# Decoder layer on one core: cross-attention's first scores and the spreadings moved in front of the value product, value projection grouped by rows

**Profiler page.** The page is one execution under the profiler, slowest core; times in us unless marked ns, Lnnn a source line. Parts: engine busy times, 40 slices in busy tenths (PEclk is TensorE's granted clock), DMA queues, the critical chain, the costliest instruction groups (busy, mean ns, idle before and its releaser), DMA issues.

```text
span 2224.2 us, 35272 instructions
## 1 busy us (share of the span) xinstructions
PE 1628.9 (73%) x9612; PEld 1082.5 (49%) x9612; DVE 1490.7 (67%) x3681; ACT 1468.7 (66%) x3672; POOL 326.8 (15%) x1060
## 2 busy tenths in 40 slices
PE   4655656767888788788778878877598888765980
PEld 2333333445555555455445555554365555454870
DVE  3879988887788877778788777777732232434324
ACT  5888888779888877777889878768443443421220
POOL 1121211111111111111111111112001000401005
PEclk8777778789999999899899998998787998887995
DMA  3000000000000000000100010000000331102323
GB/s 97 16 9 9 25 8 16 9 22 18 16 28 16 18 16 26 22 16 16 34 18 16 16 32 16 16 18 9 8 15 17 124 135 43 65 0 67 95 85 105
DMA packets 59518, 74.21 MB, mean 33 GB/s; under 512 B 5744, under 2 KB 52336, under 8 KB 58992
## 3 DMA queue, kind: packets, MB, share of 16 engines
q1 hardware_dynamic: 56176, 62.94, 9.2%
q0 software_dynamic: 3072, 8.39, 1.2%
HBM read 51.39 MB, written 19.92 MB: 32 GB/s over the span
## 4 chain that ended last, share of the span: by engine, by line
PE 39%; issue 26%; DVE 24%; ACT 5%; POOL 3%; DVEq 2%; DMA 1%; POOLq 0%; SPq 0%; ACTq 0%
PE sc L565 7%; PE os_ps L579 5%; PE pt L571 5%; PE bank_b L730 4%; DVE next L1049 4%; PE ox_ps L579 3%; DVE below L1038 3%; DVE neg_max L1096 3%; DVE ps_sb L1087 2%; PE sc L814 2%; PE bank_a L556 2%; PE bank_a L555 1%; POOL y_pick L536 1%; DVE below L1046 1%; PE bank_a L589 1%
## 5 line engine op out<-in xcount | busy, mean ns | idle before, releaser
L842 ACT ACTIVATE side_unused<-s_sb,neg_cut 128x512 bf16<-128x512 f32 x512 | 366.3, 736 | 0.0
L865 ACT ACTIVATE px_sb<-sc,neg_max 128x512 f32<-128x512 f32 x256 | 174.7, 693 | 203.6 <-DVE neg_max L1096 203.6
L1096 DVE TENSOR_REDUCE neg_max<-sc 128x1 f32<-128x512 f32 x256 | 164.4, 684 | 208.7 <-PE sc L565 208.4
L1087 DVE SCALAR_TENSOR_TENSOR ps_sb<-s_sb,found,ps_sb 128x512 f32<-128x512 f32 x256 | 181.5, 745 | 121.5 <-issue 88.2
L834 ACT ACTIVATE s_sb<-sc 128x512 f32<-128x512 f32 x256 | 151.2, 602 | 139.5 <-PE sc L565 139.4
L571 PE MATMUL pt<-ident,ps_sb 128*128 128x128 f32 x1024 | 152.1, 291 | 99.3 <-ACT px_T L877 51.1
L579 PE MATMUL os_ps<-ps_T,vs_sb 128*64 128x256 f32 x1024 | 179.4, 511 | 37.6 <-DVE rows_ok L1068 37.6
L846 ACT ACTIVATE side<-s_sb,neg_cut 128x512 bf16<-128x512 f32 x256 | 183.8, 727 | 22.4 <-POOL neg_cut L444 22.4
L571 PEld LDWEIGHTS pt<-ident,ps_sb 128*128 128x128 f32 x1024 | 116.3, 147 | 159.4 <-issue 92.1
L571 PE MATMUL pt<-ident,px_sb 128*128 128x128 f32 x1024 | 166.8, 312 | 36.2 <-ACT px_sb L865 34.8
L877 ACT COPY px_T<-pt 128x512 f32<-128x512 f32 x256 | 139.6, 601 | 72.5 <-PE pt L571 71.1
(11 more groups left out here) (227 smaller groups left out, 3453.4 us busy)
## 6 DMA issues: line engine op xcount, KB each, us to landing
ws_pair<-w_self SPq DMA_DIRECT2D x96, 128.0 KB, 2.0
wx_pair<-w_cross SPq DMA_DIRECT2D x96, 128.0 KB, 2.0
x_pages<-blank SPq DMA_DIRECT2D x2, 2944.0 KB, 15.7
x_page<-x_pages SPq DMA_DIRECT2D x23, 256.0 KB, 2.9
y_rows<-y_page SPq DMA_DIRECT2D x23, 256.0 KB, 2.1
w_gu<-w_gate_up SPq DMA_DIRECT2D x8, 512.0 KB, 4.7
x_T<-xT SPq DMA_DIRECT2D x4, 512.0 KB, 4.1
x_res<-x SPq DMA_DIRECT2D x4, 512.0 KB, 4.0
```

Source lines behind the costliest of these rows:

```text
L842: ins = nc.scalar.activation(side_unused[:, i, :], s_sb[:, j, i, :], ACT.Sign, bias=neg_cut[:, j, c, i:i + 1], scale=1.0, accum_out=sides[ ...
L865: nc.scalar.activation(px_sb[:, k, :], sc[h][:], ACT.Exp, bias=neg_max[:, k:k + 1], scale=1.0, accum_out=sumx[:, pair % 2, at:at + 1]).the ...
L1087: nc.vector.scalar_tensor_tensor(out=ps_sb[:, i, :], in0=s_sb[:, g % RING, i, :], scalar=found[:, g % RING, 1, i:i + 1], in1=ps_sb[:, i, : ...
L1096: nc.vector.tensor_reduce(neg_max[:, k:k + 1], sc[h][:], AX.X, ALU.max, negate=True).then_inc(max_ready, 1)
```

**Timings so far.**

| what | us |
|---|---|
| time, median of 3 runs | 2233.16 (2232.95 to 2234.3) |
| time of the profiled execution | 2225.99, span 2224.2, granted clock 0.864 |
| busy in 560 to 1560 us (both attentions) | PE 802.5, DVE 789.5, ACT 812.1 |
| waits in 560 to 1560 us: ACT s_sb L834 for PE sc L565 | 86.0 in 35 waits |
| the same: ACT px_sb L865 for DVE neg_max L1096 | 86.1 in 37 waits |
| waits in 1560 to 1960 us: DVE neg_max L1096 for PE sc L565 | 149.8 in 42 waits |
| the same: ACT vx_sb L934 for PE bank_a L556 | 20.3 in 9 waits |

**Task.**

```python
# x (4, 512, 256), context (4, 512, 192), 16 heads of 64, 8 experts, float32
def self_attn(x):                      # per head
    dots = q @ k.T * 256 ** -0.5
    dots = where(dots >= 51st largest of its row, dots, -max)
    return softmax(dots) @ relu(v)     # then @ W_out + b_out
def cross_attn(x, context):            # q from x, k and v from context
    return softmax(q @ k.T * 64 ** -0.5) @ v   # then @ w_o + b_o
def ffn(x):                            # two of 8 experts per row
    return sum(weight_e * ((silu(x @ gate_e) * (x @ up_e)) @ down_e))
x = layernorm(x + self_attn(x))
x = layernorm(x + cross_attn(x, context))
x = layernorm(x + ffn(x))
```

**Modification.** Within a period on TensorE, `cross_scores(p, 0)` and the two `spread_inverse` blocks now stand in front of the self-attention value product instead of behind it, and the scores also in front of the spreadings. In `project_v`, of both attentions, the four products over the first 128 input rows are issued first, then the four over the rest; the start flag is on the first matmul of the bank alone, the stop flag on the last.

```diff
             def project_v(w, in0, in1, rows):
-                for c in range(NT):
-                    tok = slice(c * P, (c + 1) * P)
-                    nc.tensor.matmul(bank_a[:, tok], in0[:, tok], w[:, 2, 0, :], start=True, stop=False)
-                    last = nc.tensor.matmul(bank_a[:, tok], in1[:, tok], w[0:rows, 2, 1, :], start=False, stop=True)
+                for part, source in enumerate((in0, in1)):
+                    for c in range(NT):
+                        tok = slice(c * P, (c + 1) * P)
+                        last = nc.tensor.matmul(bank_a[:, tok], source[:, tok], w[0:(P, rows)[part], 2, part, :], start=(part == 0 and c == 0), stop=(part == 1 and c == NT - 1))
                 return last
...
                 self_scores(p, 0)
                 turn_cross(p, 2 * c - 1)
+                cross_scores(p, 0)
+                n = spread_self(p)
+                if n is not None:
+                    pe.wait_ge(invs_ready, n + 1)
+                    after(pe, added, outs_before(p))
+                    after(pe, qks_ready, 2 * pairs_before(p))
+                    after(pe, qkx_ready, 2 * crossed_before(p))
+                    spread_inverse(bank_b, invs[:, n % 2]).then_inc(invs_spread, 1)
+                n = spread_cross(p)
+                if n is not None:
+                    pe.wait_ge(invx_ready, n + 1)
+                    after(pe, vs_copied, pairs_before(p))
+                    pe.wait_ge(qkx_ready, 2 * crossed_before(p))
+                    spread_inverse(bank_a, invx[:, n % 2]).then_inc(invx_spread, 1)
                 if weigh is not None:
...
                     weigh_values(os_ps, vs_sb[:, weigh // 2 % 3], ps_T, weigh % 2).then_inc(pvs_done, 1)
-                n = spread_self(p)
...
-                n = spread_cross(p)
...
-                cross_scores(p, 0)
                 turn_self(p, 0)
```

More of the change, by code:

```diff
@@ L692, in _ @@
                     spread_inverse(bank_a, invx[:, n % 2]).then_inc(invx_spread, 1)
-                cross_scores(p, 0)
+                if weigh is not None:
+                    for h in range(2):
+                        pe.wait_ge(turned_s[h], 2 * (weigh + 1))
+                    pe.wait_ge(vs_copied, weigh // 2 + 1)
+                    after(pe, ok_read, 2 * upto(p - 2, NG))
+                    if weigh % 2 == 0:
+                        after(pe, os_ready, weigh // 2)
+                    weigh_values(os_ps, vs_sb[:, weigh // 2 % 3], ps_T, weigh % 2).then_inc(pvs_done, 1)
                 turn_self(p, 0)
```

**Outcome.** The kernel needs nearly the same time, 0.29% more.

The changed kernel takes 2238.49 us (median of 20 runs, 2234.47 to 2243.53), the kernel before beside it 2232.66 us; the ratio is 1.0029, 95% interval 1.002 to 1.0038. It is slower by 0.3%, where 2190 us had been forecast. The profiled execution took 2239.64 us, span 2237.8 us, mean granted clock 0.85 of full speed; the one before lay at the fast end of its runs (span 2224.2), so the two traces differ by 13.6 us where the medians differ by 6, and differences of stages against the kernel before hold some 7 us of this.

A forecast was written before the change was run, and what follows sets the result against it. With both attentions running no engine was taken as saturated; the loop of TensorE, VectorE and ScalarE closes through cross-attention's scores. Gains of 25 + 12 + 6 = 43 us off 2233 gave 2190 us, range 2162 to 2216 us.

The forecast's parts named there:

- The scores' early place: Where both attentions run: cross-attention's scores come 1 to 2 us earlier, recovering half of VectorE's 51.6 us wait, 25 us.
- The way to the slower side: Shared periods: TensorE idles about 1 us for the bank in each of 39, time about 2250 us; chance of slower 0.08.
- The regrouped projection: Cross-attention's value projection: pairs 0.42 to 0.22 us apart; 12 us in last 12 head pairs, 6 us in first 20.
- The sum: Whole kernel: 25 us from the scores plus 12 and 6 us from the projection, 43 us off 2233.

**Why the prediction was wrong.**

The main cause of the measured outcome: with cross-attention's first scores in front of the self-attention value product, TensorE reaches them before ScalarE has emptied the two score banks, and stands idle, 82.3 us from 560 to 1560 us where it was 1.7 us. The value product, which could have run in a good part of that time, comes behind. The order alone takes the kernel from 2231.8 to 2288.7 us; the regrouped value projection alone takes it to 2197.6; both together give 2238.5. With the regrouped projection and the scores behind the value product but ahead of the spreadings the kernel takes 2180.1 us and the idle time is 4.5 us. With the scores ahead of both and the spreadings put back it takes 2239.4; with the spreadings alone in front it takes 2192.6.

Point by point:

- **The scores' early place would bring 25 us: wrong, and this is the step that failed.** Half of VectorE's wait of 51.6 us for the scores was indeed recovered (26.7 us are left), but a wait that shrinks is no time saved. The stretch with both attentions grew by 45.9 us. VectorE's time came back as waiting for output products (15.3 to 67.1 us) and for `qs_high` (11.2 to 30.5 us), ScalarE's wait for self-attention's second scores rose from 86.0 to 128.6 us: all of it work that stands behind the value product in TensorE's order.
- **The way to the slower side was named, and mis-sized.** That TensorE would stand for the banks was put as about 1 us of idle time in each of 39 periods, 2250 us, with a chance of 0.08 for slower. The idle time is 82.3 us in 35 waits, 2.35 us each. The trace of the kernel before had shown what was needed: ScalarE was still emptying the banks while the value product ran, and the product was thus the work that hid the copies (timeline of the kernel before, an even period and a spreading one):

```profile
1066.54 1.97 PE L571 MATMUL pt<-ident,px_sb 128*128 128x128 f32 x8
...
1068.65 0.60 ACT L834 ACTIVATE s_sb<-sc 128x512 f32<-128x512 f32 x1
...
1090.00 1.97 PE L571 MATMUL pt<-ident,px_sb 128*128 128x128 f32 x8
...
1093.21 3.39 PE L579 MATMUL os_ps<-ps_T,vs_sb 128*64 128x256 f32 x16 [1.24 <-DVE rows_ok L1068]
...
1093.70 0.63 ACT L834 ACTIVATE s_sb<-sc 128x512 f32<-128x512 f32 x1
```

The copy ends 0.7 and 2.4 us behind the transposing here; over 35 shared periods of that kernel it is 1.3 us in the even ones and 3.0 us in the spreading ones, some 75 us in all. The old order had a wait as well: with the regrouped projection TensorE stood 39.1 us at the value product for `rows_ok` and 1.6 us at the scores. The change thus adds some 42 us of idle time there, and the shared stretch is 50 us longer (1004.6 to 1054.7 us).
- **Where the idle time costs.** From one inverse sum of cross-attention to the next (one head pair) the regrouped kernels can be laid side by side, 18 pairs from about 550 us on. Output products are those with the output weights (L730). In the six pairs without them the new order takes 307.4 us for 304.5; in the twelve with them, where TensorE has 3.72 us more in a period, 716.0 us for 668.2. 48 of the 51 us are lost in those twelve. Idle time of TensorE is free only where it has time to spare.
- **The lower clock takes a share, and is not the main cause.** In an even period of the changed kernel the granted clock was 1.00 from 1130 to 1134 us and 0.50 (1.2 and not 2.4 GHz) from 1134.9 to 1141; it had fallen a little before the 2.24 us of idle time, behind waits of 1.72 and 0.89 us, and the value product took 3.13 us. With the product done once more in the idle time of the even periods it took 1.95 us and the mean granted clock rose from 0.88 to 0.91. That took 12.7 us off the eight even periods with output products, of the 23.1 us that they had lost, but the eleven spreading periods without them grew by 8.7 us, and the kernel took 2237.8 us. The Trainium skill (TensorE: Matmul & The Clock Gate, "What's actually happening") has TensorE's clock set by how busy it has lately been. The trace agrees: the level fell behind those waits and was 1.00 again from 1141.3 us, behind 4 us of work without a pause, and with the filler in the idle time it stayed at 1.00 through that part of the period. In the spreading periods the share of the clock stays open.
- **Nothing passes a waiting matmul.** In the changed kernel the value product's last input was ready at 1134.00 us and TensorE then stood 2.24 us; the product started at 1138.76, 1.58 us after the scores. From 560 to 1560 us it starts at least 0.9 us after them in every period. The Trainium skill (TensorE: Matmul & The Clock Gate, "The mechanism") says that matmuls start and end in program order; the trace agrees.
- **The regrouped projection: right in mechanism, too small in size.** It was counted at 18 us and measured 34, of which the traces place 27. In the shared stretch 4 us came for 6 expected; with cross-attention alone 24 for 12. The estimate took 0.42 us from pair to pair, which is the spacing at the full clock. In that stretch four of the last ten projections ran at the lower level, 0.72 us apart, 5.86 us for the projection where the regrouped form mostly takes 2.24. The Trainium skill (TensorEngine Tiling (Array Packing), "Key Properties") says that a change of tiling mode drains the engine. That fits the alternation of 128 and 64 rows; no run tells it from another cause of the wider spacing. Start and stop flags changed too, but self-attention's projection, all of 128 rows, had the same change of flags and stayed at 1.95 us.
- **The sum.** 25 + 18 us off was forecast; measured are 34 us off and 57 us on, with an overlap of 16 us, as the shorter projection is worth 21 us in the shared stretch under the new order and 4 under the old one.

**What to carry to other kernels.**

Before moving work forward in an engine's queue, look at when its own inputs and banks are ready, period by period, and at what now runs in that time: the work that it overtakes may be what hides another engine's copy. A wait that shrinks on one engine counts as a gain only if nothing in the loop gets later for it; read it in the stretches where the engine that is made to wait has the least to spare. Where a change has two parts, measure each alone: here a gain of 34 us lay under a loss.

**What the runs showed of the hardware.**

- Matmuls of 128 and of 64 rows in turn start in pairs 0.42 us apart at the full clock and 0.72 us at the lower level; sixteen take 3.3 us and 5.86 us. Grouped by rows, sixteen take 2.14 to 2.24 us at the full clock, and 3.19 and 3.51 us in two places where the granted clock was 0.70 and 0.58.
- Here work that fills idle time raised the granted clock (0.88 to 0.91) and did not move the time (2238.5 and 2237.8 us), as it left the waits as they were: the scores started 4.45 us after self-attention's with the filler and 4.44 us without.
